# One token tile's second-layer matmuls moved between the two first-layer halves of the next tile, and one last wait dropped on GpSimd

**Trace summary.** One profiled execution on the slowest core, in us unless ns is written; L12 is line 12 of the kernel. 1 busy time (PEld: TensorE's weight loads), 2 busy tenths in 40 slices (PEclk: granted clock), 3 DMA queues, 4 the chain that ended last, 5 costly groups with the idle time before them and its releaser, 6 DMA issues.

```text
span 790.1 us, 14121 instructions
## 1 busy us (share of the span) xinstructions
PE 756.9 (96%) x4819; PEld 462.7 (59%) x4820; DVE 452.4 (57%) x678; ACT 412.4 (52%) x832; POOL 236.4 (30%) x277
## 2 busy tenths in 40 slices
PE   8999989999999999999999989999999999999992
PEld 3555434333433435334353435655999999999992
DVE  3559787777788676887768115833443333433330
ACT  2553377776666675776756872111344444344430
POOL 3875341311122121221113221276023232232322
PEclk9999999999999999999999999999999999999997
DMA  5986672234432234441330017296233332323321
GB/s 166 274 249 167 184 212 81 76 101 102 109 94 56 69 91 110 102 100 44 79 92 3 10 56 265 62 345 200 62 47 48 52 47 47 47 47 48 49 44 20
DMA packets 60192, 80.08 MB, mean 101 GB/s; under 512 B 8816, under 2 KB 47472, under 8 KB 60144
## 3 DMA queue, kind: packets, MB, share of 16 engines
q1 hardware_dynamic: 52560, 69.58, 31.8%
q0 software_dynamic: 7152, 9.34, 7.4%
q10 hardware_dynamic: 432, 0.53, 0.2%
HBM read 49.86 MB, written 29.56 MB: 101 GB/s over the span
## 4 chain that ended last, share of the span: by engine, by line
PE 79%; DVE 12%; issue 3%; ACT 2%; POOL 1%; DMA 1%; DVEq 0%; POOLq 0%; ACTq 0%
PE ps L1436 18%; PE ps L1298 11%; PE ps L1282 10%; DVE maxes L774 9%; PE ps L1444 8%; PE ps L1263 7%; PE ps L1456 7%; PE ps L1237 4%; PE ps L1465 4%; PE ps L1336 2%; PE ps L1312 2%; PE ps L1266 1%; PE ps L1425 1%; ACT arena L589 1%; PE ps L1187 1%
## 5 line engine op out<-in xcount | busy, mean ns | idle before, releaser
L774 DVE TENSOR_REDUCE maxes<-ps 128x2 f32<-128x1024 f32 (+3 forms) x256 | 252.7, 1022 | 76.6 <-PE ps L1266 41.0
L589 ACT ACTIVATE arena<-ps 128x512 f32<-128x512 f32 (+3 forms) x512 | 239.7, 519 | 94.3 <-PE ps L1282 90.9
L1282 PE MATMUL ps<-arena 98*128 98x512 bf16 (+3 forms) x512 | 168.7, 343 | 4.2 <-ACT arena L589 3.4
L1263 PE MATMUL ps<-arena 96*128 96x512 bf16 (+3 forms) x512 | 156.2, 340 | 7.2 <-DVE maxes L774 7.0
L1436 PEld LDWEIGHTS ps<-arena,V 128*128 128x128 f32 x1248 | 145.2, 192 | 1.9
L1436 PE MATMUL ps<-arena,V 128*128 128x128 f32 x1248 | 145.5, 275 | 0.0
L1282 PEld LDWEIGHTS ps<-arena 98*128 98x128 bf16 x512 | 48.5, 97 | 139.7 <-ACT arena L589 122.2
L1298 PE MATMUL ps<-arena 128*32 128x512 f32 (+3 forms) x1024 | 115.9, 524 | 2.6 <-issue 1.2
L1167 POOL DMA_INDIRECT out<-arena x39 | 60.6, 1553 | 171.9 <-ACT arena L686 169.0
L937 DVE SCALAR_TENSOR_TENSOR arena<-arena,ps 128x512 f32<-128x512 f32 x39 | 26.8, 688 | 108.2 <-ACT arena L680 108.2
L1113 POOL TENSOR_SCALAR_AFFINE_SELECT arena<-arena 128x512 f32<-128x512 f32 x64 | 40.6, 634 | 135.0 <-ACT arena L589 134.5
(11 more groups left out here) (147 smaller groups left out, 729.3 us busy)
## 6 DMA issues: line engine op xcount, KB each, us to landing
stacks<-arena SPq DMA_DIRECT2D x32, 384.0 KB, 3.1
arena<-stacks SPq DMA_DIRECT2D x64, 192.0 KB, 3.5
arena<-in_We SPq DMA_DIRECT2D x24, 512.0 KB, 7.7
arena<-stacks SPq DMA_DIRECT2D x64, 128.0 KB, 3.4
arena<-routed_rows SPq DMA_DIRECT2D x39, 129.0 KB, 2.1
arena<-stacks SPq DMA_DIRECT2D x64, 64.0 KB, 3.6
routed_rows<-pad SPq DMA_DIRECT2D x9, 387.0 KB, 4.5
out<-arena SPq DMA_DIRECT2D x16, 128.0 KB, 3.1
```

What stands on the lines that cost most here:

```text
L589: act.activation(prob[:, v % 4, h, q0:SEQ], ps[:, b_bank(b, g, h)[0], q0:SEQ], ACT.Exp, scale=SCALE).then_inc(exp_done, 1)
L774: dve.tensor_reduce(maxes[:, r, y, 2 * pair:2 * pair + 2, qt], ps[:, slot:slot + 2, 0:keys], AX, ALU.max).then_inc(a_maxed, 1)
L1263: mm = pe.matmul(ps[:, slot + s, 0:keys], stk[0:ROWS, g, 2 * y, h, P * qt:P * qt + P], stk[0:ROWS, g, 2 * y + 1, h, 0:keys], start=True, s ...
L1282: pe.matmul(ps[:, bank, q0:SEQ], stk[0:STACKED, g, 2 * y + 1, h, P * j:P * j + P], stk[0:STACKED, g, 2 * y, h, q0:SEQ], start=True, stop=T ...
```

**Old kernel.**

| what | value |
|---|---|
| time, median of 3 runs (lowest, highest) | 793.38 us (790.93, 793.97) |
| the profiled execution: its time, its span | 791.86 us, 790.1 us |
| TensorE busy, whole span | 756.9 us, 96% |
| TensorE busy in 650 to 700 us, in the middle of the routed stage | 50.00 of 50.00 us, granted clock 1.00 |
| VectorE, ScalarE, GpSimd busy in the same stretch | 18.67, 21.63, 13.95 us |
| TensorE busy in 775 to 791 us | 1.11 of 16.00 us |

**Task.**

```python
gates = jax.nn.sigmoid(xf @ Wg)
vals, idx = jax.lax.top_k(gates, TOP_K)
vals = vals / vals.sum(axis=-1, keepdims=True)
w = jnp.zeros((T, E), x.dtype).at[jnp.arange(T)[:, None], idx].add(vals)
shared = jax.nn.silu(xf @ Ws1) * (xf @ Ws3) @ Ws2
h = jax.nn.silu(jnp.einsum('td,edf->tef', xf, We1)) * jnp.einsum('td,edf->tef', xf, We3)
routed = jnp.einsum('tef,efd,te->td', h, We2, w)
out = (shared + routed) / (N_SHARED + TOP_K)
```

**Modification.** In `up` the half m becomes a parameter, with the waits on the transposed rows and on the hidden rows of two tiles back kept for half 0. The turn of TensorE becomes: half 0 of tile t+1, transposes of tile t+2, `down` of tile t, half 1 of tile t+1. For the first tile both halves follow each other as before. In GpSimd's program the last `add_rows` no longer waits for its DMA to land and no longer passes on a turn; SyncE's program already ended with a wait for all 39 adds (`row_added`), and keeps it.

```diff
-            def add_rows(rt, r):
+            def add_rows(rt, r, last=False):
...
-                pool.wait_ge(row_added, 16 * (rt + 1))
-                pool.sem_inc(add_turn, 1)
+                if not last:
+                    pool.wait_ge(row_added, 16 * (rt + 1))
+                    pool.sem_inc(add_turn, 1)
...
-                add_rows(rt, rt % 4)
+                add_rows(rt, rt % 4, rt == RTILES - 1)
...
-            def up(t, r):
-
-                pe.wait_ge(xT_ready, XT0 + t + 1)
-                pe.wait_ge(hid_ready, HID0 + t - 1)
-                for m in range(2):
-                    pe.wait_ge(w3_chosen if m else w1_chosen, t + 1)
...
+            def up(t, r, m):
+
+                if m == 0:
+                    pe.wait_ge(xT_ready, XT0 + t + 1)
+                    pe.wait_ge(hid_ready, HID0 + t - 1)
+                pe.wait_ge(w3_chosen if m else w1_chosen, t + 1)
...
-            up(0, 0)
+            up(0, 0, 0)
+            up(0, 0, 1)
...
                     this = expert(rt)
-                    up(rt + 1, r + 1)
+                    up(rt + 1, r + 1, 0)
                     rows_to_columns(rt + 2, (r + 2) % 4, i + 1 + (r + 2) // 4)
                     down(rt, r, this)
+                    up(rt + 1, r + 1, 1)
             for rt in range((RTILES - 2) // 4 * 4, RTILES):
                 if rt + 1 < RTILES:
-                    up(rt + 1, rt + 1)
+                    up(rt + 1, rt + 1, 0)
                 if rt + 2 < RTILES:
                     rows_to_columns(rt + 2, (rt + 2) % 4, (rt + 2) // 4 + 1)
                 down(rt, rt, expert(rt))
+                if rt + 1 < RTILES:
+                    up(rt + 1, rt + 1, 1)
```

More of the change, by code:

```diff
@@ L1426, in rows_to_columns @@
                 mm.then_inc(xt_done, 1)
-            def up(t, r):
-                pe.wait_ge(xT_ready, XT0 + t + 1)
-                pe.wait_ge(hid_ready, HID0 + t - 1)
-                for m in range(2):
-                    pe.wait_ge(w3_chosen if m else w1_chosen, t + 1)
[L1434 to L1438, removed]
+            def up(t, r, m):
[3 more added lines that the diff above has]
+                pe.wait_ge(w3_chosen if m else w1_chosen, t + 1)
+                for f in range(FT):
+                    for k in range(KT):
+                        mm = pe.matmul(ps[:, 1 + 2 * m + r % 2, P * f:P * f + P], w13_now[:, r % 2, m, k, P * f:P * f + P],
+                                       xT[:, r % 2, k], start=k == 0, stop=k == KT - 1)
+                mm.then_inc(up_done, 1)
             def down(t, r, e):
```

**Effect.** The edit hardly moved the run time (-0.45%).

| | before | after |
|---|---|---|
| time, median of 20 runs | 791.92 us (790.93 to 794.31) | 787.85 us (787.05 to 791.91) |
| ratio, 95% interval | | 0.9955 (0.9942 to 0.9967) |
| profiled execution: time, span | 791.86, 790.1 us | 789.45, 787.7 us |
| first matmul of `up` in the routed stage, to start of the last add | 560.62 to 780.17: 219.55 us | 562.60 to 780.06: 217.46 us |
| start of the last add to the end of the span | 9.9 us | 7.6 us |

A forecast was written before the change was run, and what follows sets the result against it. The prediction took TensorE to set the pace of the routed stage, with the gain at its end. From 793.4 us it took 1.8 for the phase, added 0.2 for the last `down`, took 0.3 for GpSimd's wait: 791.5 us, range 789.0 to 793.6.

The forecast's parts named there:

- the program's end: Behind the last add's issue: 8.4 us to the span's end, 3.6 us of them DMA, the rest closing work.
- the price of GpSimd's dropped wait: At the kernel's end: dropping GpSimd's last wait gains 0.3 us, since it lies beside SyncE's, which stays.
- the right condition for a gain above 0.5%: At the kernel's end: GpSimd's end must have been a serial 2 us or more behind its wait; chance 0.13.
- the turn stays at 5.52 us: TensorE's routed loop: the pieces are reordered and none removed, so each turn still takes 5.52 us.
- the slack: Between a tile's half 1 and its `down`: shrinks from 3.79 to 2.0 us, some 1.2 us remain, nothing waits.
- the phase of 1.79 us: Routed stage: every `down` but the last comes 1.79 us earlier, moving the chain to the last add forward as much.
- A small term: At the last `down`: it waits some 0.8 us for its hidden rows, costing a tenth or two at most.

**Why the prediction was right about TensorE's shift and wrong about the program's end.**

The prediction gave 791.5 us with a range of 789.0 to 793.6; the kernel took 787.85 us. It forecast 1.9 us off a time before of 793.4. The time before, the median of three runs then, is 791.92 us over twenty, which is 1.5 us of the miss. The other 2.2 us (4.07 measured between the medians against 1.9) are in the kernel.

**The main cause.** The change shortened the routed stage (the expert layers, tile by tile, up to the kernel's end), by the traces, from 229.5 to 225.1 us, at two places at its very end. 2.3 us come from GpSimd: its closing DRAIN, the instruction that it runs at the program's end, takes 5.87 us and is the last thing that the core waits for. With its own wait for the last add (its indirect DMA that adds the last tile to the output) dropped, that DRAIN runs from the end of the add's instruction and hides the landing; with the wait dropped alone, the distance from the last add's start to the end fell from 9.9 to 7.7 us and the last add started as late as before. 2.1 us come from TensorE's order: with the order alone the last add started 217.46 instead of 219.55 us into the stage, and the distance behind it stayed (9.9 us before, 10.0 with the order alone). Each count is of one profiled execution; the lowest timed runs agree with it (2.0 us less with the wait dropped alone, 1.8 with the order alone, 3.9 with both).

**The step that failed: the price of GpSimd's dropped wait.** The prediction took 0.3 us for it, since "GpSimd's dropped wait lies beside SyncE's, which stays". The wait does lie beside SyncE's. But what comes behind the two is not alike: SyncE's DRAIN takes 7 ns and GpSimd's 5,868 ns. The prediction saw 8.4 us from the end of the last add's instruction to the end, took 3.6 us of DMA off them, though these count from the instruction's start, called the rest "the program's end" and did not ask which engine spent it. Behind the landing 6.1 us were left (784.0 to 790.1 us), nearly all of them GpSimd's DRAIN. It named the right condition for a gain above 0.5%, a serial end of GpSimd of 2 us or more, and gave such a gain 13%. The condition held, at 2.3 us; the gain came out at 0.45%, inside the 0.5% that the prediction held likeliest, but that is no merit of its sum, which had less than half of it. With two more GpSimd instructions behind the last add, the end moved back by the 1.9 us that they took, so the cost counts from GpSimd's last instruction, whatever its DMA does.

**Right: the turn stays at 5.52 us, and the slack is enough.** The prediction said that one tile's work on TensorE, the turn, would take as long as before and that no second layer inside the loop would have to wait. The turn was 5.52 us in both orders. The prediction gave the hidden rows 1.2 us to spare; they have 1.28.

**Right: the phase of 1.79 us.** Every second-layer step but the last comes half a first layer earlier, and only the second-last matters, since the last add waits for the landing of the one before. With the new order in the turns behind the loop alone and the old one in the 36 turns of the loop, the last add started 1.22 us earlier, and 2.09 earlier once TensorE's 0.87 us pause behind the loop is taken out. The loop's reorder saved nothing turn by turn.

**Missed: a pause behind the loop.** Before, TensorE lost 0.55 us where it leaves its loop: 0.29 of issue, and 1.99 for 1.73 us in the next second layer. The chain of waits before:

```profile
766.60 0.22 PE ps L1425 x2
766.81 0.29 issue
767.10 1.99 PE ps L1444 x8
```

After, this pause is gone. It was 0.26 us with only the wait dropped, 0.87 with the new order behind the loop alone, and none in three traces with the new order everywhere. TensorE's program is the same before and with only the wait dropped, so the pause is not fixed by the order alone, and the 0.55 us of it in the account below are those of one execution. It goes with how late TensorE's queue reads the tile's expert number into a register (a load of about 0.3 us that started at 766.1 us for a second layer at 767.10 before, at 764.9 for one at 767.00 after). In the loop's code that read stands ahead of the turn's first layer, behind the loop right ahead of the second layer; no run moved it. What makes the queue late at the loop's exit was not isolated. The page "Runtime: NRT & Kernel Launch" of the Trainium skill, section "Instruction fetch mechanics", says that a taken branch breaks the sequential prefetch of instructions. The traces do not show this as the cause of the pause: inside the loop, whose closing branch is taken too, the turns follow without a gap, and the one transfer of instructions near the exit came before the pause in the kernel before (between 763 and 765 us) and behind it with the new order behind the loop alone (between 769 and 771 us, the pause at 768.0).

**A small term too small.** The last second layer now waits for its hidden rows: a cost of "a tenth or two at most" was forecast, 0.25 us was measured (780.06 - 775.34 = 4.72 us between the last two adds instead of 780.17 - 775.70 = 4.47). The wait was 0.93 us instead of the 0.8 of the forecast, and the second layer behind it took 2.00 us instead of 1.73. So the last add now waits for the last second layer and no longer for the landing of the add before it.

The account: 1.79 (phase) + 0.55 (pause) - 0.25 (late last step) = 2.09 us, as measured to the last add, where the prediction's terms gave 1.6 (1.8 - 0.2), and 2.3 us behind it, 4.4 us in all. The traces' 4.4 is above the 3.6 us of the ratio, whose interval reaches from 2.6 to 4.6 us.

**What to carry to other kernels.**

Look at what each engine still does behind its last useful instruction, line by line at the program's end: where one engine's closing work is much longer than the others', let that engine reach it first and leave the last wait to another. In a loop that one engine fills without a gap, an order that only shifts a dependent step earlier changes no turn; its worth is the shift once, at the end, and only if the end hangs on that step. A step that breaks a chain at the end can just make the next one the last (here the last second layer), so price both.

**What the runs showed of the hardware that was not expected.**

GpSimd's DRAIN at the end of the program took 5.87 us in each of the three kernels in which it began behind a landing, and ended 5.9 us behind the last GpSimd instruction in the other three; TensorE's took 1.64 to 2.16, VectorE's 0.70, ScalarE's 0.50 and SyncE's 0.007 us.

Far upstream, in code that the change does not touch, one late instruction on VectorE and a fall of TensorE's granted clock behind it shifted all that follows in three of the six profiled executions. VectorE's instruction at line 856 in the kernel with only the new order and in the kernel after (timeline), and then what TensorE did in the kernel after:

```profile
106.77 1.31 DVE L856 TENSOR_SCALAR tbp<-row_sb,tanh_g 128x256 f32<-128x256 f32 x1 [0.94 <-ACT tanh_g L577]
```

```profile
106.03 3.06 DVE L856 TENSOR_SCALAR tbp<-row_sb,tanh_g 128x256 f32<-128x256 f32 x1 [0.94 <-ACT tanh_g L577]
...
110.33 0.52 PE L1264 MATMUL ps<-arena 96*128 96x512 bf16 x1 [1.12 <-DVE maxes L774]
```

The instruction took 3.05 or 3.06 us in the three executions that entered the routed stage late (562.60, 563.30 and 563.43 us) and 1.31 us in the three that entered it early (560.43, 560.62 and 560.89 us). In the slow three it ended about when GpSimd's memset of line 1060 did, which began behind it (109.09 and 108.94 us in the kernel after), in the fast three while that memset still ran; what holds it back was not isolated. TensorE then waited 1.12 us for VectorE, and its granted clock fell. In 110 to 115 us of the kernel after and of the kernel with only the new order (columns: window, its length, busy us of each engine, then granted clock, DMA share, GB/s):

```profile
110.00:115.00 5.00, 4.67 (x18) 1.31 (x19) 4.04 (x5) 2.06 (x4) 0.46 (x1) 0.66 1.02 217
```

```profile
110.00:115.00 5.00, 4.83 (x28) 1.51 (x31) 4.24 (x5) 4.02 (x9) 1.25 (x3) 1.00 1.01 226
```

In the first, the granted clock was 0.66 on average (the lower level, 1.2 of 2.4 GHz, for most of the stretch), and 18 matmuls began where the other had 28; in the 5 us before, at a granted clock of 1.00 in both, TensorE had been busy 2.55 us where the other had 3.34. Against the kernel with only the new order, the kernel after lost 1.3 us by the wait (its line-1264 matmul at 110.33 for 109.78 us, though it had been 0.73 us ahead) and another 1.2 us by its second group of line 1299 (at 116.57 for 114.79 us), the stretch in which the clock was low. It struck kernels of both orders, so it is no effect of the change, but the 2 to 3 us are as large as either half of the gain.
